# Small steps of a graph-attention kernel: shifts moved to GpSimd, maxima read from PSUM, two broadcasts made by the weight load

**Profiler page.** How to read it: one execution, slowest core, us unless ns; L and a number is a source line. 1 busy time by engine, 2 the same in 40 slices (tenths; PEclk the granted TensorE clock), 3 DMA queues, 4 the chain that set the end, 5 groups by cost and what they waited for, 6 DMA issues and landing times.

```text
span 521.6 us, 15609 instructions
## 1 busy us (share of the span) xinstructions
PE 416.6 (80%) x6544; PEld 392.1 (75%) x6544; DVE 469.0 (90%) x736; ACT 456.3 (87%) x548; POOL 400.6 (77%) x200
## 2 busy tenths in 40 slices
PE   0867999789789698697978988697987998579930
PEld 0546999589788698596976878687986898569930
DVE  4177799999999999998999999999999999996796
ACT  3499999999999989999899989999999999996202
POOL 3129799999967798579977699979999699999401
PEclk9988899979979989798989899899998999797985
DMA  5654929377205923178033943169022422100021
GB/s 111 97 222 128 215 102 151 95 198 131 89 34 171 164 78 123 44 219 150 1 123 93 210 107 123 40 201 167 4 83 84 165 82 83 52 31 1 3 82 40
DMA packets 14387, 56.00 MB, mean 107 GB/s; under 512 B 1584, under 2 KB 1968, under 8 KB 10224
## 3 DMA queue, kind: packets, MB, share of 16 engines
q1 hardware_dynamic: 12144, 46.62, 24.4%
q0 software_dynamic: 2176, 8.39, 16.1%
HBM read 75.71 MB, written 4.46 MB: 154 GB/s over the span
## 4 chain that ended last, share of the span: by engine, by line
POOL 24%; issue 24%; DVE 21%; ACT 17%; PE 12%; POOLq 0%; DVEq 0%; ACTq 0%
POOL g L384 21%; ACT g L601 12%; DVE g L727 6%; PE acc L503 5%; PE mps L524 3%; DVE sumg L731 3%; DVE xp L839 3%; DVE xp L836 3%; POOL rs L372 2%; ACT xn L637 2%; PE fps L471 1%; DVE summ L746 1%; DVE xp L828 1%; ACT mask L621 1%; DVE agg L898 1%
## 5 line engine op out<-in xcount | busy, mean ns | idle before, releaser
L384 POOL TENSOR_SCALAR g<-s1bc,bigs 128x1024 uint8<-128x1024 f32 x161 | 339.1, 2107 | 57.8 <-PE acc L503 23.1
L601 ACT ACTIVATE g<-s1bc,bigs 128x1024 fp8e4<-128x1024 f32 x335 | 352.5, 1136 | 0.1
L503 PE MATMUL acc<-xp,g 128*128 128x102 bf16 x4096 | 215.7, 216 | 33.4 <-DVE sumg L731 31.4
L503 PEld LDWEIGHTS acc<-xp,g 128*128 128x128 fp8e4 x4096 | 209.6, 100 | 37.2 <-issue 36.5
L727 DVE TENSOR_TENSOR g<-g,mask 128x2048 uint32<-128x2048 uint32 x64 | 148.3, 2318 | 7.2 <-ACT g L601 3.3
L524 PE MATMUL mps<-xp,mask 128*128 128x136 bf16 x1536 | 128.0, 248 | 26.2 <-DVE summ L746 26.2
L524 PEld LDWEIGHTS mps<-xp,mask 128*128 128x128 fp8e4 x1536 | 122.8, 105 | 27.7 <-issue 27.5
L372 POOL TENSOR_TENSOR rs<-var,minus_half 128x8 f32<-128x8 f32 x16 | 53.4, 3336 | 47.3 <-DVE var L888 40.1
L731 DVE TENSOR_REDUCE sumg<-acc 128x272 f32<-128x816 f32 x64 | 63.9, 999 | 0.0
L645 ACT ACTIVATE agg<-agg,shift,rs 128x128 f32<-128x128 f32 x60 | 24.0, 481 | 26.5 <-DVE shift L766 26.5
L839 DVE TENSOR_TENSOR xp<-xp 128x2176 f32<-128x2176 f32 x8 | 25.2, 3145 | 0.1
(11 more groups left out here) (77 smaller groups left out, 327.4 us busy)
## 6 DMA issues: line engine op xcount, KB each, us to landing
s1bc<-s_rows SPq DMA_DIRECT2D x32, 1024.0 KB, 6.1
adj<-in_adj_dram POOLq DMA_DIRECT2D x8, 1024.0 KB, 15.5
x_res<-in_x_dram SPq DMA_DIRECT2D x9, 512.0 KB, 3.9
x_ln<-in_x_dram SPq DMA_DIRECT2D x7, 512.0 KB, 5.6
out_dram<-x_res SPq DMA_DIRECT2D x7, 512.0 KB, 2.8
out_dram<-x_res SPq DMA_DIRECT2D x2, 256.0 KB, 2.0
s_rows<-sT SPq DMA_DIRECT2D x8, 32.0 KB
w_sb<-in_L_gnn_W_dram SPq DMA_DIRECT2D x1, 64.0 KB, 3.7
```

The lines of the kernel that those rows point to most:

```text
L384: pool.tensor_scalar(gu8[:, h % NG, j, :], s1bc[:, h, :], BIG, bigs2[p][:, j, h:h + 1], ALU.mult, ALU.add).then_inc(gen_pool, 1)
L503: last = nc.tensor.matmul(acc[h % 2][:, t, 0:CP].rearrange("p (a c) -> p a c", a=PARTS), g8[:, h % NG, j, t * P:(t + 1) * P], xp16[p][:, j ...
L601: nc.scalar.activation(g8[:, h % NG, j, :], s1, ACT.Relu, bias=bigs2[p][:, j, h:h + 1], scale=BIG, saturate=False).then_inc(gen_act, 1)
```

**Old kernel.**

| item | value |
|---|---|
| median of the timed runs | 519.85 us |
| the profiled execution's own time, and its span | 523.36 us, 521.6 us |
| busy time: VectorE (DVE), ScalarE (ACT), GpSimd (POOL), TensorE (PE) | 469.0, 456.3, 400.6, 416.6 us |
| as shares of the span | 90%, 87%, 77%, 80% |
| the chain that ended last, by engine | POOL 24%, issue 24%, DVE 21%, ACT 17%, PE 12% |
| GpSimd, idle before its tiles `g`, and before the inverse roots | 57.8 us, 47.3 us |

**Computes.**

```python
h = jnp.maximum(_layernorm(x), 0.0)
Wh = (h @ W).reshape(B, N, H, D)
s1 = einsum('bnhd,d->bnh', Wh, a1); s2 = einsum('bnhd,d->bnh', Wh, a2)
e = s1[:, :, None, :] + s2[:, None, :, :] + edge_emb[adj]
e = where(e > 0, e, 0.2 * e)
e = where(adj == 0, -1e9, e)
alpha = softmax(e, axis=2)
h2 = einsum('bijh,bjhd->bihd', alpha, Wh)
hn = (h2 - mean(h2)) * rsqrt(var(h2) + 1e-5) * gamma + beta
out = x + elu(hn)
```

**Modification.** The shift is made on GpSimd, right behind the root, by a negation and a product. VectorE reads the broadcast maxima from PSUM, so that the copy goes, and the diagonal goes too: the maxima themselves, repeated along a stride of zero, are the weights, and the identity is the moving operand. The sum of h is repeated in the same way. The copy of the exponents scaled by the slope goes; ScalarE applies the slope as the scale of a second exponential. VectorE takes waits before it writes new means, since GpSimd now reads them.

```diff
-            def inverse_roots(half, done):
-                pool.tensor_tensor(rs[:, half, :], var[:, half, :], minus_half[:, :], ALU.pow).then_inc(done, 1)
+            def inverse_roots(n, half, roots, negated, done):
+                pool.tensor_tensor(rs[:, half, :], var[:, half, :], minus_half[:, :], ALU.pow).then_inc(roots, 1)
+                pool.wait_ge(roots, n + 1)
+                pool.tensor_scalar(nrs[:, half, :], rs[:, half, :], -1.0, None, ALU.mult).then_inc(negated, 1)
+                pool.wait_ge(negated, n + 1)
+                pool.tensor_tensor(shift[:, half, :], mv[:, half, :, 0], nrs[:, half, :], ALU.mult).then_inc(done, 1)
...
-                pe.wait_ge(hrep_done, n + 1)
-                nc.tensor.matmul(fps[:, P:2 * P], hsum_rep[:, :], w_sb[:, :], start=True, stop=True).then_inc(s_ps, 1)
+                nc.tensor.matmul(fps[:, P:2 * P], hsum[:, 0:1].broadcast_to([P, P]), w_sb[:, :], start=True, stop=True).then_inc(s_ps, 1)
...
-                pe.wait_ge(diag_done, n + 1)
-                nc.tensor.matmul(ps[:, 0:H], ones[:, :], smax_diag[:, :], start=True, stop=True).then_inc(m_ps, 1)
+                pe.wait_ge(smax_done, n + 1)
+                nc.tensor.matmul(ps[:, 0:H], smax[:, 0:1].broadcast_to([H, P]), ident[0:H, 0:H],
+                                 start=True, stop=True).then_inc(m_ps, 1)
...
                     if front and h == 5:
-                        pe.wait_ge(m_done, b + 2)
+                        pe.wait_ge(expo_step, (b + 1) * 3 + 2)
                         node_values(b + 1, 0, T)
...
-            def h_rep(n):
-                act.wait_ge(hT_done, n + 1)
-                nc.scalar.activation(hsum_rep[:, :], hsum[:, :].broadcast_to([P, P]), ACT.Copy).then_inc(hrep_done, 1)
...
-                nc.scalar.activation(factor[p], expo[:, 0:2, :, :], ACT.Exp).then_inc(exp_done, 1)
-                nc.scalar.activation(rho[p][:, :, :], expo[:, 2, :, :], ACT.Exp).then_inc(exp_done, 1)
+                for c in range(2):
+                    nc.scalar.activation(factor[p][:, c, :, :], expo[:, 0, :, :], ACT.Exp,
+                                         scale=SLOPE if c else 1.0).then_inc(exp_done, 1)
+                nc.scalar.activation(rho[p][:, :, :], expo[:, 1, :, :], ACT.Exp).then_inc(exp_done, 1)
...
# VectorE, ln_in
+                if not (isinstance(n, int) and n < 2):
+                    dve.wait_ge(ln_shift, n)
...
-            def shifts(n, half, roots, done):
-                dve.wait_ge(roots, n + 1)
-                v.scalar_tensor_tensor(shift[:, half, :], mv[:, half, :, 0], -1.0, rs[:, half, :], ALU.mult,
-                                       ALU.mult).then_inc(done, 1)
...
-            def max_diagonal(n):
-
-                dve.wait_ge(smax_done, n + 1)
-                v.tensor_scalar(smax_diag[:, :], ident[0:H, 0:H], smax[:, 0:1], None, ALU.mult).then_inc(diag_done, 1)
-
-            def keep_max(n, ps=fps):
+            def shift_scores(n, ps=fps):
+
                 dve.wait_ge(m_ps, n + 1)
-                v.tensor_copy(m_bc[:, :], ps[:, 0:H]).then_inc(m_done, 1)
-            def shift_scores(n):
-
-                dve.wait_ge(m_done, n + 1)
-                m = m_bc[:, :].rearrange("p (a h) -> p a h", a=1).broadcast_to([P, T, H])
+                m = ps[:, 0:H].rearrange("p (a h) -> p a h", a=1).broadcast_to([P, T, H])
...
+                v.tensor_tensor(expo[:, 1, :, :], sn[:, :, 0:H], m, ALU.add).then_inc(expo_step, 1)
                 v.tensor_tensor(expo[:, 0, :, :], sn[:, :, H:2 * H], m, ALU.subtract).then_inc(expo_step, 1)
-                v.tensor_tensor(expo[:, 2, :, :], sn[:, :, 0:H], m, ALU.add).then_inc(expo_step, 1)
...
-                v.tensor_scalar(expo[:, 1, :, :], expo[:, 0, :, :], SLOPE, None, ALU.mult).then_inc(expo_step, 1)
-                v.tensor_scalar(expo[:, 2, :, :], expo[:, 2, :, :], RHO_CAP, 1.0 - SLOPE, ALU.min, ALU.mult).then_inc(expo_step, 1)
+                v.tensor_scalar(expo[:, 1, :, :], expo[:, 1, :, :], RHO_CAP, 1.0 - SLOPE, ALU.min, ALU.mult).then_inc(expo_step, 1)
...
# VectorE, out_stats
+                dve.wait_ge(ln_shift, 2)
+                if not is_zero(n):
+                    dve.wait_ge(p_shift, n)
```

More of the change, by code:

```diff
@@ L48, in gat_block @@
     PACK_SHIFT = 5
-    CONSTS = 10
+    CONSTS = 9
     LAST_ORDER = [1, 0]
@@ L107, in gat_block @@
         ident = sb("ident", [P, P], F32)
-        ones = sb("ones", [H, P], F32)
         minus_half = sb("minus_half", [P, T], F32)
@@ L124, in gat_block @@
         rs = sb("rs", [P, 2, T], F32)
+        nrs = sb("nrs", [P, 2, T], F32)
         shift = sb("shift", [P, 2, T], F32)
@@ L128, in gat_block @@
         hsum = sb("hsum", [P, 1], F32)
-        hsum_rep = sb("hsum_rep", [P, P], F32)
         sn = sb("sn", [P, T, 2 * H], F32)
@@ L136, in gat_block @@
         smax = sb("smax", [H, 1], F32)
-        smax_diag = sb("smax_diag", [H, H], F32)
-        m_bc = sb("m_bc", [P, H], F32)
-        expo = sb("expo", [P, 3, T, H], F32)
+        expo = sb("expo", [P, 2, T, H], F32)
         rho = [sb(f"rho{p}", [P, T, H], F32) for p in range(2)]
@@ L196, in gat_block @@
         p_roots = sem("p_roots")
+        p_neg = sem("p_neg")
+        ln_neg = sem("ln_neg")
         p_shift = sem("p_shift")
@@ L200, in gat_block @@
         hT_done = sem("hT_done")
-        hrep_done = sem("hrep_done")
         s_ps = sem("s_ps")
@@ L213, in gat_block @@
         smax_done = sem("smax_done")
-        diag_done = sem("diag_done")
         m_ps = sem("m_ps")
-        m_done = sem("m_done")
         expo_step = sem("expo_step")
@@ L354, in _ @@
             pool.memset(ident[:, :], 0.0).then_inc(ident_zero, 1)
-            pool.memset(ones[:, :], 1.0).then_inc(consts, 1)
             pool.memset(minus_half[:, :], -0.5).then_inc(consts, 1)
@@ L363, in _ @@
             for b in range(R):
-                pool.wait_ge(consts, 6 + b)
+                pool.wait_ge(consts, 5 + b)
                 pool.affine_select(out=pack[:, :], in_=pack[:, :], compare_op=ALU.not_equal, fill=float(2 ** PACK_BITS[b]),
@@ L391, in _ @@
                 pool.wait_ge(ln_var, n + 1)
-                inverse_roots(n, ln_roots)
+                inverse_roots(n, n, ln_roots, ln_neg, ln_shift)
             gen(0, 0, 1)
@@ L408, in batch @@
                         pool.wait_ge(p_var, b)
-                        inverse_roots(1, p_roots)
+                        inverse_roots(b - 1, 1, p_roots, p_neg, p_shift)
                     if h == 3 and ahead:
                         pool.wait_ge(ln_var, b + 3)
-                        inverse_roots(0, ln_roots)
+                        inverse_roots(b + 2, 0, ln_roots, ln_neg, ln_shift)
             for b in range(Bn):
@@ L416, in _ @@
             pool.wait_ge(p_var, Bn)
-            inverse_roots(1, p_roots)
+            inverse_roots(Bn - 1, 1, p_roots, p_neg, p_shift)
         @block.tensor
@@ L540, in _ @@
             node_values(0, 0, T // 2)
-            pe.wait_ge(m_done, 1)
+            pe.wait_ge(expo_step, 2)
             node_values(0, T // 2, T)
@@ L624, in exps @@
             def exps(n, p):
-                act.wait_ge(expo_step, (n + 1) * 4)
-                nc.scalar.activation(factor[p], expo[:, 0:2, :, :], ACT.Exp).then_inc(exp_done, 1)
-                nc.scalar.activation(rho[p][:, :, :], expo[:, 2, :, :], ACT.Exp).then_inc(exp_done, 1)
+                act.wait_ge(expo_step, (n + 1) * 3)
+                for c in range(2):
+                    nc.scalar.activation(factor[p][:, c, :, :], expo[:, 0, :, :], ACT.Exp,
+                                         scale=SLOPE if c else 1.0).then_inc(exp_done, 1)
+                nc.scalar.activation(rho[p][:, :, :], expo[:, 1, :, :], ACT.Exp).then_inc(exp_done, 1)
             def unit_in(n):
@@ L656, in _ @@
             h_out(0)
-            h_rep(0)
             unit_in(1)
@@ L668, in batch @@
                     if front and h == 0:
-                        step = lambda: (h_out(b + 1), h_rep(b + 1))
+                        step = lambda: h_out(b + 1)
                     if front and h == 1:
@@ L758, in ln_in @@
                 settle(dve)
+                if not (isinstance(n, int) and n < 2):
+                    dve.wait_ge(ln_shift, n)
+                    settle(dve)
                 for t in range(T):
@@ L793, in row_max @@
                 v.reduce_max(smax[:, :], ps[0:H, 0:P], axis=AX.X).then_inc(smax_done, 1)
-            def max_diagonal(n):
-                dve.wait_ge(smax_done, n + 1)
-                v.tensor_scalar(smax_diag[:, :], ident[0:H, 0:H], smax[:, 0:1], None, ALU.mult).then_inc(diag_done, 1)
-            def keep_max(n, ps=fps):
+            def shift_scores(n, ps=fps):
                 dve.wait_ge(m_ps, n + 1)
-                v.tensor_copy(m_bc[:, :], ps[:, 0:H]).then_inc(m_done, 1)
-            def shift_scores(n):
-                dve.wait_ge(m_done, n + 1)
-                m = m_bc[:, :].rearrange("p (a h) -> p a h", a=1).broadcast_to([P, T, H])
```

(23 more changed lines are left out.)

**After the run.** Run time went down by 0.53%.

The changed kernel takes 518.69 us (median of 16 runs, 517.18 to 520.48) against 520.88 us (519.33 to 523.29) for the kernel before on the same chips: a ratio of 0.9947, 95% interval 0.9931 to 0.9963. That is 2.8 us less, between 1.9 and 3.6; the differences in this text are worked out from such ratios, and the plain medians lie 2.2 us apart, within that interval. The profiled execution of the kernel before (523.36 us) was one of its longest and that of the changed kernel (517.88 us) one of its shorter ones, so the two traces lie 5.5 us apart, twice the timed difference. They are read here for where time sits, not for its total.

The account below looks back on a forecast made before the run. No single engine was taken to bound the middle graphs; VectorE was tightest, with the chain of waits passing to GpSimd and back, and on ScalarE in the second graph. 9 us less 3 gave about 6 us: 514 us, range 507 to 522.

Parts of the forecast that it names:

- The sum of the removed steps: VectorE: diagonal 5.8, shifts 5.4, scaled exponents 4.9, copy of maxima 1.3 us; of 17.4 us about 9 leave the path.
- wait for something shared with GpSimd: VectorE's small steps: means far above what 64 or 8 elements need; part of the wait moves to the next small step.
- The price of GpSimd's new steps: GpSimd, two small steps behind each of 16 roots: 0.3 to 0.5 us a root, 5 to 8 in all, 2 to 3 showing.
- strongest way to the other side: Each small GpSimd step takes 0.7 us, adding over 20 us and delaying its tiles: about 525 us; chance of slower 0.18.
- ScalarE's wait for the shift: ScalarE, ahead of the second LayerNorm: 26.5 us idle until VectorE's late shift; moving it gives room, counted as nothing alone.
- The direction: Whole kernel: faster by over 0.3%, chance 0.67; within 0.3%, 0.15; slower by over 0.3%, 0.18.

Follow-up runs that it names:

- The spread sum alone: The kernel before with only the sum of h taken as weights along a stride of zero, sparing ScalarE eight copies; 0.9987 (0.9962 to 1.0013).

**Why the gain came, but at half the size.**

**The main cause.** The gain is not in the steps that were taken out or moved, but in two that stayed: the additions of the broadcast maxima to the scores, which now read the maxima from PSUM instead of a copy in SBUF. Their mean fell from 536 and 529 ns to 211 and 213 ns. The kernel before with this edit alone came to 0.9953 of its time (95% interval 0.9927 to 0.9978), 2.4 us less; the changed kernel with the copy and the SBUF operand put back came to 1.0002 of the kernel before (0.9978 to 1.0026), so by the ratio the whole gain of 2.8 us was gone. That this edit carries the gain is shown by these two times; how the shorter additions bring the end of the kernel forward is not (see what stays open).

**Why they are faster.** With both operands in SBUF one of the two took 0.9 to 1.1 us in four of the five middle graphs and 0.5 us in the fifth, its neighbour 0.2 us; a GpSimd tile running beside them took at least 1.1 us. Each of these long additions ended 0.07 to 0.08 us after a GpSimd tile had ended, so they wait for the tile. With one operand in PSUM none of the 16 additions took over 0.23 us. The Trainium skill, "SBUF — State Buffer", section "Who interferes with whom", says that a VectorE instruction with two SBUF inputs contends with a GpSimd instruction that reads SBUF, and its section "Summary: rules for kernel authors" that the one that issues second is blocked until the first finishes; by that rule an addition with one PSUM operand is free of it, and the trace agrees, with 0.21 against up to 1.1 us. Two SBUF operands are not the only case: the scaled exponents and the step behind them, which read one SBUF tile and constants, need 0.2 us and took up to 1.0 us too.

**The sum of the removed steps.** The prediction counted the diagonal, the shifts, the scaled exponents and the copy as 17.4 us of VectorE and took half of it, 9 us, as really gone from the path. This is the step that failed. With the diagonal, the copy and the scaled exponents made again by VectorE into tiles that nobody reads, the kernel kept the whole gain (0.9943, interval 0.9921 to 0.9966). With the shifts back on VectorE it kept it too (0.9946, 0.9925 to 0.9967). Each of these groups is worth nothing within about 1.4 us. All of them together are too, within about 1.6 us: the kernel with the additions read from PSUM and every one of these steps still on VectorE came to 0.9953, against 0.9947. The spread sum alone gave 0.7 us, within its interval of nothing. The prediction did see that these small steps wait for something shared with GpSimd, but it looked for the gain in those that go, and left out the two whose operand changes place.

**Where VectorE's time went.** VectorE was spared 18.7 us of busy time in the traces, and 13 us of it became idle time there, some 16 us by the timed gain. In the five middle graphs its waits for TensorE's mask product grew from 2.6 to 5.7 us: between two such products VectorE had just enough to do, so the diagonal and a shift taken from that stretch only made it arrive early; with the three steps made again, the diagonal among them, this wait was 2.9 us. The waits ahead of the means grew by 1.5 us, since the change has VectorE also wait there, for GpSimd having read the old ones; with the shifts back on VectorE and these waits gone it was as before. Waits for tiles of ScalarE and GpSimd came to 2.4 us. Six more steps a graph on VectorE in the last head, 8.7 us, cost 2.9 us; but the split behind them, with two SBUF operands, waited 6.0 us less, so VectorE's busy time had grown by 3.3 us only.

**The price of GpSimd's new steps.** The prediction took 0.3 to 0.5 us a root for the two small steps and 2 to 3 us in the end. The two steps took 0.81 and 0.46 us, 20.2 us in all, of which the roots gave back 13.5 (53.4 to 39.9 us), as the wait for VectorE's mask now often fell on the step behind the root. The effect on the time was nil: the kernel without them is at 0.9946, with them at 0.9947. The prediction's strongest way to the other side, 0.7 us a step and 525 us, was nearly right about the cost of a step and wrong about the path.

**ScalarE's wait for the shift.** The prediction counted nothing for it, rightly, but put the wait down to the shift's late place in VectorE's order. Moving the shift left the idle time ahead of the second LayerNorm at 25.3 us, from 26.5: three quarters of it are the one wait of the last graph (18.1 us before, 19.1 after), which hangs on VectorE's variances. The direction and the range (507 to 522 us) held; the size, 6 us, was twice what came.

**What stays open.** No single engine was shown to cap the rest. Sparing ScalarE 47 us took only 1.2 us from the kernel before and 3.1 us from the changed one; adding 24 copies to ScalarE in the changed kernel, 5.6 us of busy time in its trace, cost 3.2 us. Nor do the traces show the way from the additions to the end of the kernel. The copy, the additions and the exponents of all eight graphs took 18.7 us before and 7.0 us after; but they took 10.1 us with the additions alone read from PSUM, which kept the gain, 10.0 us with the copy put back, which lost it, and 11.2 us with three dropped steps made again, which kept it. So the time that VectorE spends in this stretch does not order the measured times. One reading is that an addition with two SBUF operands, unlike the other steps, ends late enough to delay the exponents and the next mask; that was not tried by itself.

**What to carry to other kernels.**

Look at the place of the operands before counting instructions: a small VectorE step with two SBUF operands beside a busy GpSimd can wait for the rest of a GpSimd tile, here up to 1.1 us for a step of 0.2, and the same step with one operand in PSUM did not. In a kernel whose engines are all 80 to 90% busy, busy time taken from one of them is not a gain; price it by the wait that ends last where the step sits, and expect only the part that no other engine's delivery covers. A change of many parts is best split, since here one edited operand made nearly all of the gain.

**What was not expected of the hardware.**

- The wait for GpSimd does not fall on every step: in the kernel before, from the second graph on, two or three of the five or six small VectorE steps between a part sum and the next mask took 0.5 to 1.1 us and the others 0.2 us, so taking the wait from one often moves it to the next. With the additions read from PSUM, the scaled exponents behind them took 0.75 us in a graph in which they had taken 0.21 us; with the scaled exponents made again in the changed kernel, the step behind them fell from 450 to 290 ns on average.
- GpSimd's power of 128x8 elements took 1.67 us when nothing stood in its way and up to 3.8 us beside VectorE's 2.3 us mask, which has two SBUF operands. In one graph of the kernel before, the power began 0.01 us after the mask (293.24 and 293.23 us) and took 3.81 us. In the changed kernel it began 0.01 us ahead of the mask (287.78 and 287.79 us) and took 1.67 us; the mask took 2.33 us, and the negation behind the power, 0.24 us where nothing ran beside it, took 0.68 us and ended 0.1 us after the mask.
- A weight load of one column repeated along a stride of zero took no longer than that of a written-out matrix: 210 ns against 243 ns for the sum, 195 ns in both kernels for the maxima.
